# Two-layer grouped-convolution gate: statistics and low part of tiles 2 and 3 placed earlier, scale blocks in two stages, one loop order from the second convolution on

## The diff under test

Steps of the prologues are reordered and the prologues end earlier, so that the loop order of every engine runs from n = 1. Waits of TensorE that only the old order needed are taken out, and `mean_x2` at n = 0 waits for the same `thw` as in the loop. TensorE's warm-ups ahead of the first convolution go from 8 + 20 + 10 to 8 + 8 + 26 + 14 products; the 20 behind it stay. No arithmetic changes.

```diff
# GpSimd
             def scale_blocks(n):
...
+            def scale_bases(n):
+
                 for la in range(LAYERS):
                     g.tensor_scalar(v_blk[:, la], ones_blk[:], col("v_base", la), ...)
...
             run_steps([(deviation, 0), (normalise, 0), (half_scale, 0), (deviation, 1), (normalise, 1), (low, 1),
-                       (half_scale, 1), (totals, 0), (gate_columns, 0), (scale_blocks, 0), (gate_mean, 0), (gate_rstd, 0),
-                       (deviation, 2), (half_scale, 2), (normalise, 2), (low, 2), (totals, 1), (gate_columns, 1)],
+                       (half_scale, 1), (deviation, 2), (half_scale, 2), (normalise, 2), (low, 2), (totals, 0),
+                       (gate_columns, 0), (gate_columns, 1), (gate_mean, 0), (scale_blocks, 0), (gate_rstd, 0),
+                       (scale_bases, 0)],
# ScalarE
-            run_steps([(square_x, 0), (high, 0), (square_x, 1), (high, 1), (softmax_gn_b, 0), (scale_cat, 0), (gates, 0),
-                       (slope1, 0), (square_x, 2), (square_gate, 0), (slope2, 0), (high, 2), (exponent, 0), (gates, 1),
-                       (square_x, 3), (slope1, 1), (tanh_weights, 0)],
+            run_steps([(square_x, 0), (high, 0), (square_x, 1), (high, 1), (softmax_gn_b, 0), (square_x, 2), (scale_cat, 0),
+                       (high, 2), (gates, 0), (slope1, 0), (gates, 1), (slope2, 0), (square_gate, 0)],
# VectorE
-                       (row_sums, 1), (pivot, 1), (low, 0), (moments, 1), (setup_scales, 0), (variance, 1),
-                       (setup_weights, 0), (setup_vectors, 0), (largest_cat, 0), (setup_shares, 0),
-                       (column_sums, 0), (gate_input, 0), (row_sums, 2), (setup_bases, 0), (mean, 2), (prelu1, 0),
-                       (gate_rows, 0), (setup_low_blocks, 0), (column_sums, 1), (gate_input, 1), (variance, 2),
-                       (prelu2, 0), (branch_sums, 0), (sum_second, 0), (logits, 0), (row_sums, 3), (softmax, 0),
-                       (sum_gate, 0), (constant_terms, 0), (mean, 3), (column_sums, 2), (gate_input, 2), (prelu1, 1),
-                       (kappa, 0)],
+                       (row_sums, 1), (pivot, 1), (low, 0), (moments, 1), (setup_scales, 0), (row_sums, 2), (variance, 1),
+                       (setup_weights, 0), (mean, 2), (setup_vectors, 0), (largest_cat, 0), (setup_shares, 0),
+                       (variance, 2), (column_sums, 0), (gate_input, 0), (setup_bases, 0), (column_sums, 1),
+                       (gate_input, 1), (row_sums, 3), (prelu1, 0), (gate_rows, 0), (column_sums, 2), (gate_input, 2),
+                       (gate_rows, 1), (prelu2, 0), (setup_low_blocks, 0)],
# TensorE
-                need(pe, "thw", n if n.n == 0 else n + 2 if (n + 2).live else n + 1 if (n + 1).live else n)
+                need(pe, "thw", n + 2 if (n + 2).live else n + 1 if (n + 1).live else n)
...
-                if n.n == 1:
-                    need(pe, "logits", n - 1)
-                if n.n == 2:
-                    need(pe, "kap", n - 2)
...
-                if n.n == 0:
-                    need(pe, "thw", n + 1)
...
-                       (warm_up(zps[1], 20), 0), (setup_shares, 0), (warm_up(zps[1], 10), 0), (first, 0), (second, 0),
-                       (hw_gates, 0), (third, 0), (mean_x, 2), (fourth, 0), (fifth, 0), (var_x, 2),
-                       (warm_up(wps, 20), 0), (mean_x2, 0), (weights_gx, 0), (first, 1), (second, 1), (mean_x, 3),
-                       (hw_gates, 1), (third, 1), (constants, 0), (weights, 0), (fourth, 1), (hw_gates, 2), (var_x, 3),
-                       (fifth, 1)],
+                       (warm_up(zps[1], 8), 0), (mean_x, 2), (warm_up(zps[1], 26), 0), (var_x, 2), (setup_shares, 0),
+                       (warm_up(zps[1], 14), 0), (first, 0), (second, 0), (hw_gates, 0), (third, 0), (hw_gates, 1),
+                       (fourth, 0), (fifth, 0), (warm_up(wps, 20), 0)],
```

## The computation

```python
def layer(x, ...):                     # twice: x = x + effm(gn(x))
    gx   = gn(x)                       # mean and variance of 32 channels x 1024 pixels
    hw   = w_hw @ concat(row_means(gx), column_means(gx)) + b_hw
    gate = gx * sigmoid(hw_rows) * sigmoid(hw_columns)
    x1   = (gate - mean(gate)) * rsqrt(var(gate) + eps) * gn_w + gn_b
    br1  = prelu(conv3x3(gx, w_b1)) + gx
    br2  = prelu(conv3x3(gx, w_b2, dilation=2)) + gx
    x2   = w_cat @ concat(br1, br2) + b_cat
    wgt  = softmax(mean(x1)) @ x2 + softmax(mean(x2)) @ x1
    return x + gx * sigmoid(wgt)
```

## Baseline

| What | Value |
|---|---|
| Time of the profiled execution | 166.05 us |
| Its span on the slowest core (core 1) | 164.2 us |
| Spans of the eight cores | 161.6 to 164.2 us |
| Granted TensorE clock, core 1 | 0.945 |
| Busy: PE (TensorE) | 135.3 us (82%) |
| Busy: DVE (VectorE) | 119.2 us (73%) |
| Busy: ACT (ScalarE) | 74.1 us (45%) |
| Busy: POOL (GpSimd) | 93.5 us (57%) |
| Chain that ended last | PE 25%, DVE 25%, POOL 18%, issue 15%, ACT 8%, DMA 4% |

### Profiler output for the unedited kernel

One profiled execution on the slowest core, in us unless ns is written; L12 is line 12 of the kernel. 1 busy time (PEld: TensorE's weight loads), 2 busy tenths in 40 slices (PEclk: granted clock), 3 DMA queues, 4 the chain that ended last, 5 costly groups with the idle time before them and its releaser, 6 DMA issues.

```text
span 164.2 us, 3904 instructions; the slowest of 8 cores (161.6 to 164.2 us)
## 1 busy us (share of the span) xinstructions
PE 135.3 (82%) x1462; PEld 71.1 (43%) x1462; DVE 119.2 (73%) x264; ACT 74.1 (45%) x117; POOL 93.5 (57%) x173
## 2 busy tenths in 40 slices
PE   0269999999994743999999969969997999699870
PEld 0269984494541322434534433434343344234430
DVE  0886984789997343677899999799887746784751
ACT  4350802454443146434845381756356427224533
POOL 7543913969935895892199569939870850500000
PEclk9999999999999598589999999996999999869998
DMA  4998999840499006973963198449908774100203
GB/s 137 250 297 205 216 193 204 188 104 0 110 219 205 4 2 152 216 168 89 218 144 85 27 216 193 98 106 218 210 7 188 182 181 203 42 0 0 93 35 128
DMA packets 12130, 22.71 MB, mean 138 GB/s; under 512 B 2256, under 2 KB 4560, under 8 KB 12112
## 3 DMA queue, kind: packets, MB, share of 16 engines
q1 hardware_dynamic: 12112, 22.47, 56.3%
HBM read 2.96 MB, written 2.10 MB: 31 GB/s over the span
## 4 chain that ended last, share of the span: by engine, by line
PE 25%; DVE 25%; POOL 18%; issue 15%; ACT 8%; DMA 4%; SPq 1%; DVEq 0%; ACTq 0%; POOLq 0%
PE zps L950 10%; DVE pre L788 5%; PE wps L1028 5%; PE wps L1039 4%; POOL gate L420 4%; DMA xin<-x_in 4%; ACT slope L547 3%; DVE wsum L862 3%; DVE pre L853 3%; POOL hl L398 3%; DVE xin L880 2%; DVE xs L724 2%; PE zps L909 2%; ACT wps L568 2%; DVE xs L716 2%
## 5 line engine op out<-in xcount | busy, mean ns | idle before, releaser
L950 PE MATMUL zps<-rep,whi 128*32 128x512 f16 (+1 forms) x768 | 66.9, 397 | 3.2 <-issue 3.2
L950 PE MATMUL zps<-rep,wlo 128*32 128x512 f16 (+1 forms) x384 | 39.2, 396 | 0.0
L950 PEld LDWEIGHTS zps<-rep,whi 128*32 128x32 f16 (+1 forms) x768 | 21.0, 97 | 32.0 <-issue 13.8
L788 DVE SCALAR_TENSOR_TENSOR pre<-zps,bias,slope 128x1024 f32<-128x1024 f32 (+1 forms) x17 | 20.7, 1216 | 9.7 <-ACT slope L547 9.7
L547 ACT ACTIVATE slope<-zps,slope_b,par 128x1024 f32<-128x1024 f32 (+1 forms) x17 | 19.5, 1150 | 7.9 <-PE zps L950 7.9
L420 POOL TENSOR_TENSOR gate<-gx,colp 128x1024 f32<-128x1024 f32 x8 | 18.9, 2364 | 3.4 <-DVE pre L853 2.9
L398 POOL TENSOR_TENSOR hl<-gx,hl 128x1024 f16<-128x1024 f32 x7 | 14.5, 2068 | 0.6
L973 PE MATMUL sps<-small,cat_t 128*128 128x1 f32 x32 | 5.1, 262 | 10.9 <-ACT thw L531 7.8
L568 ACT ACTIVATE wps<-wps,small,half_tanh 128x1024 f32<-128x1024 f32 x7 | 8.2, 1174 | 12.4 <-PE wps L1039 10.6
L538 ACT ACTIVATE junk<-gate,small 128x1024 bf16<-128x1024 f32 x8 | 9.2, 1148 | 10.1 <-POOL small L425 10.0
L1039 PE MATMUL wps<-wsum,v_blk 128*128 128x512 f32 x28 | 13.7, 613 | 0.0
(11 more groups left out here) (155 smaller groups left out, 232.8 us busy)
## 6 DMA issues: line engine op xcount, KB each, us to landing
rep<-hl SPq DMA_DIRECT2D x64, 136.0 KB, 3.0
rep<-hl SPq DMA_DIRECT2D x32, 131.8 KB, 2.5
rep<-hl SPq DMA_DIRECT2D x32, 127.5 KB, 3.0
xin<-x_in SPq DMA_DIRECT2D x3, 512.0 KB, 8.5
out<-xin SPq DMA_DIRECT2D x3, 512.0 KB, 2.6
xin<-x_in SPq DMA_DIRECT2D x2, 256.0 KB, 3.3
w_cat<-cat_in SPq DMA_DIRECT2D x1, 512.0 KB, 9.3
out<-xin SPq DMA_DIRECT2D x2, 256.0 KB, 2.1
```

Of the source, the lines that this page charges most:

```text
L788: v.scalar_tensor_tensor(pre[k][:, at], zps[k][:, at], col("bias", n.layer, k), slope[k][:, at], ALU.add, ALU.max, accum_out=sums[:, i:i + ...
L950: ins = t.matmul(zps[k][g * CG:(g + 1) * CG, half * HALF:(half + 1) * HALF], w[0:used, la, k, d, :], rows, start=(d == 0 and p == 0), stop ...
```

## Timing with the edit

The kernel now needs 0.86% less time.

| | Before | After |
|---|---|---|
| Time, median of 5 runs | 166.49 us | 165.06 us |
| Ratio after to before (95% interval) | | 0.9914 (0.9887 to 0.9941) |
| Slowest core of the profiled execution | 164.2 us | 163.1 us (core 3) |
| Fastest core | 161.6 us | 158.3 us (core 6) |
| Mean of the eight spans | 163.2 us | 160.4 us |

The account below looks back on a forecast made before the run. Prologue order, not one engine, was taken as the bound: 10.5 us saved less 5.1 for the later start gives 5.4, less 0.6 for a stall, so 166.2 - 4.8 = 161.4 us, range 158.6 to 165.2.

Parts of the forecast that it names:

- one mechanism: Prologue, first to third convolution: its order, not one engine, makes two instances take 44.8 us, against 13.5 to 14.8 each in the loop.
- the 14.8 us put in: Instances 1 and 2 after the warm-ups: each runs in loop order at the loop's 14.8 us, 29.6 us together.
- the allowance of 0.6 us for a stall: First loop pass: 0.6 us off the gain, as GpSimd makes scale blocks, deviation and bases ahead of a needed mean.
- the sum: Path through the prologue: shorter by 44.8 - 4.7 - 29.6 = 10.5 us, longer by 5.1, so 5.4 us gained.
- 5.4 us without the allowance: Whole path: net gain of 10.5 us less 5.1 us, before 0.6 us is taken off for a stall.
- 72.1: End of instances 1 and 2 in the loop order: near 72.1 us instead of 77.5.
- Eighteen more warm-ups, so the first convolution starts 5.1 us later.: Ahead of the first convolution: 18 added products, at 5.62 us for 20, move its start to near 28.6 us.
- The 20 behind it stay, 4.7 us.: Behind the first convolution: 20 warm-ups kept, filling 4.7 us of TensorE until 42.5 us.
- What follows is unchanged.: After instances 1 and 2: the rest of the kernel takes as long as before, no gain or loss.
- The way to the slower side: First loop pass stalls, instances 1 and 2 gain nothing, later start remains: about 169.5 us; slower by over 0.2%, chance 0.13.

## Looking back

### Why the prediction held in direction and missed in size

**What the change does.** The forecast of 161.4 us rested on one mechanism: the order of the prologue, not one engine, held up the stretch from the end of the first convolution to the end of the third (32.7 to 77.5 us on core 1), and a loop order from instance 1 on would shorten it. This held. On core 1 the stretch went from 44.8 us to 31.9 us, and instances 1 and 2 took 13.6 us each, less than the 14.8 us put in. TensorE's 3.2 us and 5.0 us idle stretches of before, and the low clock behind them, are gone.

**The main cause of the small gain.** The step that failed was the allowance of 0.6 us for a stall. It was meant for the first loop pass alone, and nothing at all was put in for a wait inside the first convolution. The runs showed two waits of TensorE, both made by the new order:

- VectorE makes the gate input of instance 1 behind the bases, and it and one of the bases are held up beside long GpSimd instructions (1.73 us instead of 0.26, and 2.04 instead of 0.17). The input is late, and TensorE waits 1.83 us inside the first convolution on every core. With the column sums and gate input of instance 1 moved ahead of the bases the kernel took 162.88 us instead of 165.06.
- GpSimd takes the mean of gate 1 behind the last steps of gate 0, the bases and the totals, and the squares of gate 1 and the tanh of instance 2 follow from it. Four of the cores wait 1.66 to 1.97 us for this tanh at the logits product of instance 0, three of them with a lower clock behind it. With that one mean moved ahead the kernel took 161.89 us.
- With both moves it took 159.56 us, a ratio of 0.9621 to the kernel before against 0.9914 for the change as it is. The two waits and the clock behind them cost 2.9% of the kernel before, 4.9 us.

These 4.9 us are more than the 3.4 us between the forecast gain (4.8 us) and the measured one (1.4 us), because the sum had other wrong terms, told below, and in part these made up for one another. That the rest of the sum came near (5.4 us without the allowance, and 6.3 us measured with both waits gone) is in part luck.

**Why the slowest core gained least.** The time is that of the slowest core, and a wait is followed by a low clock on some cores and not on others. From the start of the first convolution to the slope on the second branch of instance 2, which follows the third convolution's last pieces, the changed kernel takes 44.4 to 44.5 us on five cores: four had the low clock inside the first convolution and no second wait, and one (core 2) had the second wait and kept the clock throughout. The three cores whose clock fell behind the second wait take 46.2 to 46.5 us. With both moves all eight take 40.9 to 41.5 us. On core 1, the core that the forecast was read from, the third convolution ended 6.1 us earlier, where 5.4 us less the allowance were forecast; on core 3, the slowest after the change, it ended 1.5 us earlier. Later stretches add to the spread: from that slope to the end it is another 87.0 to 88.4 us. Against the forecast, the slowest core was 2.2 us late at that slope (74.9 us, where 72.1 and the allowance of 0.6 give 72.7) and took 1.5 us more behind it (88.2 us, against 86.7 on core 1 before).

**"Eighteen more warm-ups, so the first convolution starts 5.1 us later."** The forecast priced them at 0.28 us each, from a stretch of 20 that took 5.62 us; in the changed kernel 26 took 6.05 us, 0.23 us each. The convolution did start 3.4 to 5.2 us later on its cores, but not for the warm-ups as such: without the 18 it started no earlier, since TensorE then waited (2.28 us on core 3) for the squares of tile 2 and ran its remaining warm-ups at the low clock. With the 14 warm-ups directly ahead taken out it started at 23.5 to 25.5 us, near where it did before the change, waited 5.5 to 5.6 us for the gate input instead of 1.83, and the kernel took 163.53 us. The late start is for the most part not on the path.

**"The 20 behind it stay, 4.7 us."** They were put in the sum as path, and they are not: without them the logits product waited 5.3 to 5.6 us for the tanh of instance 2 and the kernel took 165.27 us. The sum added pieces of TensorE in a stretch that VectorE, GpSimd and ScalarE time. Whether the warm-ups are on the path once both waits are gone was not tried.

**"What follows is unchanged."** Nearly. Instance 3 followed instance 2 by 13.5 us before and by 14.7 us after, on every core, so 1.2 us came back. In this stretch VectorE's gate product takes 2.0 us instead of 1.2 on every core, beside GpSimd's low part of instance 4, which before was done by then (73.00 to 75.06 us on core 1, the gate product at 77.27). That this is the reason is read from the traces and was not tried by itself.

**The way to the slower side.** The forecast's case for a slower kernel, about 169.5 us, was that the first loop pass stalls behind VectorE's bases and GpSimd's steps, so that instances 1 and 2 gain nothing. It named the right engines and the right steps. It took the loss to be near 10 us, all that the loop order would give, where it was 4.9.

### What to carry to other kernels

When a prologue is reordered, follow the small steps that feed another engine's next wait (a mean of one column, a 64-wide scaling), and put them ahead of set-up work that nobody waits for yet. Moving one such step was worth 1.6% here, where the whole reordering gave 0.9%. Before warm-ups are added up as time on the path, look what waits behind them; and on eight cores read the spread of the spans, since a short wait that lowers the clock on a few cores can set the time of all.

### What the runs showed of the hardware

- A tiny VectorE instruction can last as long as what is left of a GpSimd tensor instruction: 2.04 us instead of 0.17 for 2 numbers per partition, 1.73 instead of 0.26 for 64. A reduction kept its time: with the column sums moved ahead, one of 128x1024 stood from 27.06 to 29.02 us, almost wholly beside a GpSimd instruction (27.21 to 29.27), and took 1.96 us, as elsewhere (1.93 to 1.97). It goes both ways: a GpSimd instruction on one column took 1.28 us instead of 0.19 beside a VectorE instruction of 1.28 us.
- After the same 1.83 us wait the clock fell on four cores and not on the other four, in the same program. After waits of 5.3 to 5.6 us it fell on all eight. The granted clock of core 3 was 1.00 over 44 to 50 us and 0.66 over 50 to 55 us, behind the 1.97 us wait. The Trainium skill ("TensorE: Matmul & The Clock Gate", section "What's actually happening") names two rates, 1.2 and 2.4 GHz. The trace agrees: like groups of convolution products start 0.22 us apart before the fall and 0.43 us apart behind it.
- Taking warm-ups away made the rest dearer: 14 of them took 6.03 us behind a 2.28 us wait, and 3.37 us without one.
